# Four embedding tables read by two gathers per token, and weights laid out ahead of the kernel

## The chip, the cores and the metric

The kernel runs on one core of a Trainium2 chip. The metric is the device time of one execution in microseconds (us), here the median of three runs. A second, profiled execution gives the trace from which all rows below are read. Engines are named as in the profile: PE (TensorE, with PEld for its weight loads), DVE (VectorE), ACT (ScalarE), POOL (GpSimd) and SP (SyncE), which only issues DMAs.

## The reference

A small language-model tower over 16 x 256 = 4096 tokens, width 256: an adaptive embedding, full self-attention, a top-2 mixture of experts, linear attention, and a top-1 mixture of experts. Only the first step and the layouts of some weights are touched here:

```python
CUTOFF_ENDS = [0, 5000, 10000, 50000, 267735]      # widths of the four tables: 256, 64, 64, 16
flat = inp.reshape(-1)
out = jnp.zeros((flat.shape[0], D_PROJ), jnp.float32)
for i in range(4):
    l, r = (CUTOFF_ENDS[i], CUTOFF_ENDS[i + 1])
    mask = (flat >= l) & (flat < r)
    idx = jnp.clip(flat - l, 0, r - l - 1)
    e = jnp.einsum('nd,pd->np', embs[i][idx], projs[i])
    out = jnp.where(mask[:, None], e, out)
out = out * EMB_SCALE
```

A token therefore belongs to exactly one of the four tables. Ids are drawn evenly from 0 to 267693, so some 81 in 100 fall in the last, narrowest table, 15 in 100 in the third, and 2 in 100 in each of the first two.

## The kernel before

All tensors are f32, 128 partitions, and each engine runs a program of its own that is tied to the others by semaphores. The work comes in three stages: the front (embedding, softmax attention, routing for the first mixture), the first mixture of experts, and the middle (linear attention and the second mixture).

The front works on pairs of sequences, 512 tokens, four tiles of 128 tokens each, in eight pairs `j` = 0 to 7. For a pair:

- `index(j)` (L727, DVE) copies the pair's row numbers into `row_now`; `clear(j)` (L732) sets the token buffer `c.cat` (128 x 4 tiles x 512) to zero first.
- `gather(j)` (L469, POOL) issues 16 indirect DMAs, one for each of four tiles and four tables, into the columns of `c.cat` that belong to that table (0, 256, 320 and 384). A token's number is out of bounds for three of the four tables, and those are skipped, which is why the buffer has to be zero.
- `turn_rows(j, p)` (L509, PE) transposes two of the four tiles, p = 0 or 1, ACT copies them to `catT` (L647), `embed(j, p)` (L518, PE) multiplies by the projections, and ACT stores the hidden state (L652).
- `norm_x(j)` (DVE, from L267) normalizes, `turn_x` and `queries` (L535), `scores` (L544), `maxima` (L748, DVE), the exponentials (L688, ACT), `average` (L576), `project` (L586) and `add_norm` (L759, DVE) are the attention.
- `turn_x2`, `router` (L561), `choose` (L774) and `place` (to L355) route the pair one turn later, and `send(j)` (L480, POOL) issues eight indirect DMAs that scatter its rows to the mixture's buffer.

The order is written out by hand. In the turn of pair `j`, PE does queries(j), turn_rows(j+1, 0), scores(j), turn_rows(j+1, 1), turn_x2(j-1), embed(j+1, 0), router(j-1), embed(j+1, 1), average(j), project(j), turn_x(j+1), ranks(j-1). DVE does maxima(j), clear(j+2) with index(j+2), choose(j-1), norm_x(j+1), add_norm(j), place(j-1). POOL does gather 0, 1, 2 and then gather(j+2), send(j-1) by turns. `c.cat` exists once: it can be cleared when PE has transposed the pair before, and gathered into when it is clear.

Ahead of pair 0, DVE works out the row numbers (`setup`, L209 to L228, with a transpose on PE at L205), clears `c.cat` and the block `c.zeros`, and POOL makes constants (L180 to L199). PE transposes the weights that come in the other orientation (L626: the projections, `w_qkv`, `w_out`, `gate_w`, `b1`), and DVE copies the results out of PSUM (L834). When the first pair's gathers have landed, SP writes zeros over the mixture's 8 MB buffer (L448, eight DMAs of 1 MB) and then loads what later stages need, `omega` in 16 small DMAs (L458).

Of the kernel before, what the change touches and what calls it, by code (L numbers as in the profile page):

```python
# [31 lines left out]
P = 128  # L32
# [9 lines left out]
EMB_AT = [0, 256, 320, 384]  # L42
CAT = 512
# [19 lines left out]
FRONT_STEPS, LINEAR_STEPS, POST_STEPS = 79, 172, 21  # L63


def turn(j, p):
    return 2 * j + p + 1
# [96 lines left out]
def setup(nc, ctx, c, a):  # L164

    _, sem = scope(nc, ctx, "set")
    ids = c.small([TILES, P], I32)
    ids_f = c.small([TILES, P])
    idt = c.small([P, TILES])
    sel = [c.small([P, 4, TILES]) for n in range(2)]  # L170
    ids_loaded = sem("ids_loaded")
    ids_float = sem("ids_float")
    consts = sem("consts")
    ident_ready = sem("ident_ready")
    turned = sem("turned")
    def sync(sp):
        sp.dma_start(ids[:], a.x.rearrange("b (u p) -> (b u) p", p=P)).then_inc(ids_loaded, 16)

    def gpsimd(pool):
# [4 lines left out]
                           pattern=[[-1, P]], channel_multiplier=1).then_inc(ident_ready, 1)  # L184
        pool.iota(c.iota8[:], [[1, EXP]], base=0, channel_multiplier=0,
# [13 lines left out]
        pool.memset(c.omega[:], 0.0).then_inc(consts, 1)  # L199
        pool.wait_ge(consts, 12)  # L200

    def tensor(pe):
        pe.wait_ge(ident_ready, 1)
        pe.wait_ge(ids_float, 1)
        pe.transpose(c.bank[7][:, 0:TILES], ids_f[:], c.ident[0:TILES, 0:TILES]).then_inc(turned, 1)  # L205

    def vector(dve):
        step = Steps(dve, sem("dve"), c.passed)
        step(dve.memset(c.cat[:], 0.0))  # L209
        step(dve.memset(c.proj[:, :, EMB_AT[3] + EMB_D[3]:CAT], 0.0))  # L210
        step(dve.memset(c.base0[:], 0.0))
        step(dve.memset(c.base1[:], 0.0))
        dve.wait_ge(ids_loaded, 16)
        dve.tensor_copy(ids_f[:], ids[:]).then_inc(ids_float, 1)
        dve.wait_ge(turned, 1)
        step.run(dve.tensor_copy(idt[:], c.bank[7][:, 0:TILES]))

        for i in range(4):
            step(dve.tensor_scalar(sel[0][:, i, :], idt[:], float(CUTS[i]), None, ALU.is_ge))
            step(dve.tensor_scalar(sel[1][:, i, :], idt[:], float(CUTS[i + 1]), None, ALU.is_lt))  # L220
        step.wait()
        step.run(dve.tensor_tensor(sel[0][:], sel[0][:], sel[1][:], ALU.mult))
        for i in range(4):
            step(dve.tensor_scalar(sel[1][:, i, :], idt[:], -float(CUTS[i] + NOWHERE), None, ALU.add))
        step.wait()
        step.run(dve.tensor_tensor(sel[0][:], sel[0][:], sel[1][:], ALU.mult))
        step.run(dve.tensor_scalar(c.token_row[:], sel[0][:], float(NOWHERE), None, ALU.add))
        step.run(dve.memset(c.zeros[:], 0.0))  # L228
        dve.wait_ge(consts, 12)

    return sync, gpsimd, tensor, vector


# [132 lines left out]
def front(nc, ctx, c, a):  # L366
# [4 lines left out]
    row_now = small([P, 4, PT], U32)  # L371
# [11 lines left out]
    def sb(name, shape, dt=F32):  # L383
# [9 lines left out]
    SEMS = ("indexed cleared cat_turned catT_ready emb_ready h_ready x_ready x_kept x_turned xT_ready "  # L393
# [6 lines left out]
    first_weights = carve(c.y_area)  # L400
    wqkv = first_weights([P, 6, D])
    wout = first_weights([P, DC, D])
    gate_w = c.xT_area[0][0:EXP, 0:D]
    b1 = c.xT_area[0][0:EXP * HID0 // P, D:D + P]
    feature_tmp = [sb(f"feature_tmp{n}", [P, 2]) for n in range(4)]
    proj_loaded, attn_loaded, turn_loaded, nodes_loaded, late_loaded, rows_zeroed = (
        sem(n) for n in ("proj_loaded", "attn_loaded", "turn_loaded", "nodes_loaded", "late_loaded",
                         "rows_zeroed"))
    w_turned, w_moved = sem("w_turned"), sem("w_moved")

    jobs = [(c.projT[:, k, m * P:(m + 1) * P], c.proj[:, m, k * P:(k + 1) * P])
# [2004 lines left out]
```

## Time and profile before

| | us |
|---|---|
| runs (median of 3) | 1623.47 (1618.77 to 1624.58) |
| profiled execution | 1614.3 |
| its span, first to last instruction | 1612.7 |
| front, up to the first mixture's first multiplication | 0 to about 312 |
| mean granted TensorE clock | 0.960 |
| POOL busy with L469, 128 gathers | 129.1 |

The span is the time between the first and the last instruction; the execution has 1.6 us around it. A row of the timeline gives the start, the busy time, the engine, the source line and the operation, and in square brackets how long the engine was idle before and what released it. "issue" stands for time in which the engine waited for nothing that the profile shows.

### The profile page before, as it was taken

The numbers are of one execution on the slowest core, as the hardware profiler recorded it, in microseconds if no ns is written. First come the engines' busy times: TensorE is split into PE (matmuls) and PEld (weight loads), VectorE is DVE, ScalarE is ACT, GpSimd is POOL, SyncE is SP. The second block draws the span as 40 slices with busy tenths as digits, with TensorE's granted clock in tenths as the row PEclk, the third lists the DMA queues.
The fourth block names the chain that finished last, engine by engine and source line by source line (L and its number), as shares of the span: only waits on it lengthen the run. The fifth ranks groups of instructions, "written<-read, shape, count | busy, mean of one in ns | idle before, by whom it ended". The sixth has DMA issues, their size and how long they took to land.

```text
span 1612.7 us, 24307 instructions
## 1 busy us (share of the span) xinstructions
PE 1494.6 (93%) x7290; PEld 1079.0 (67%) x7291; DVE 793.3 (49%) x2536; ACT 586.4 (36%) x1110; POOL 500.7 (31%) x527
## 2 busy tenths in 40 slices
PE   3798989899999999999889999999999999998995
PEld 2687878567666676666566677676667676766763
DVE  5266556610000000001467788786778786636443
ACT  0243434331221212214343454544353534345553
POOL 5556675230000000003344133241323020025665
PEclk9899999899999999999989999997999999989998
DMA  3500110432432424323011210101011012125331
GB/s 115 176 4 32 40 39 19 154 110 82 135 108 85 159 81 133 111 85 105 30 36 41 91 40 27 40 32 36 27 40 57 10 40 79 60 73 157 96 91 43
DMA packets 78507, 117.77 MB, mean 73 GB/s; under 512 B 13448, under 2 KB 61169, under 8 KB 77394
## 3 DMA queue, kind: packets, MB, share of 16 engines
q1 hardware_dynamic: 60930, 80.56, 15.9%
q0 software_dynamic: 17488, 36.10, 6.8%
q8 instruction: 45, 0.74, 0.2%
q14 instruction: 44, 0.36, 0.1%
HBM read 80.54 MB, written 41.07 MB: 75 GB/s over the span
## 4 chain that ended last, share of the span: by engine, by line
PE 75%; DVE 8%; issue 8%; POOL 4%; DMA 2%; ACT 2%; POOLq 0%; DVEq 0%; ACTq 0%; SPq 0%
PE banks L1528 14%; PE banks L1517 14%; PE banks L1331 6%; PE banks L1343 4%; PE banks L1605 4%; PE banks L1379 4%; PE banks L1619 4%; PE banks L1358 4%; PE banks L1360 3%; PE banks L1359 3%; POOL lin_w_area L469 3%; PE banks L518 2%; PE banks L362 2%; PE banks L1388 2%; PE banks L1419 2%
## 5 line engine op out<-in xcount | busy, mean ns | idle before, releaser
L1528 PE MATMUL banks<-lin_w_area,all_big 128*128 128x256 f32 x1024 | 225.7, 381 | 2.4 <-ACT all_big L1806 0.7
L1517 PE MATMUL banks<-lin_xT_area,lin_w_area 128*128 128x512 f32 x512 | 225.2, 596 | 2.4 <-ACT lin_xT_area L1815 1.4
L1528 PEld LDWEIGHTS banks<-lin_w_area,all_big 128*128 128x128 f32 x1024 | 193.2, 190 | 32.6 <-issue 5.5
L1806 ACT ACTIVATE all_big<-banks,all_b1T 128x512 f32<-128x512 f32 x128 | 87.7, 687 | 319.7 <-PE banks L1517 319.6
L1682 ACT ACTIVATE lin_w_area<-banks,all_f_shift,all_f_scale 128x512 f32<-128x512 f32 x128 | 99.4, 777 | 269.8 <-PE banks L1331 269.8
L1517 PEld LDWEIGHTS banks<-lin_xT_area,lin_w_area 128*128 128x128 f32 x512 | 97.4, 191 | 118.4 <-issue 93.7
L469 POOL DMA_INDIRECT lin_w_area<-in_L_tok_emb_dram,lin_late_area x128 | 129.1, 1008 | 71.4 <-issue 43.7
L1971 DVE TENSOR_TENSOR lin_x_area<-banks,all_causal 128x768 f32<-128x768 f32 x128 | 122.0, 953 | 19.6 <-PE banks L1360 9.0
L1265 POOL DMA_DIRECT2D out_moe<-lin_y_area x16 | 12.3, 769 | 366.2 <-issue 366.2
L2209 DVE TENSOR_TENSOR lin_y_area<-banks,lin_b_area 128x256 f32<-128x256 f32 x64 | 27.2, 424 | 194.5 <-PE banks L1528 194.5
L1343 PEld LDWEIGHTS banks<-lin_w_area 64*128 64x128 f32 x512 | 41.8, 193 | 120.0 <-issue 97.7
L1964 DVE SCALAR_TENSOR_TENSOR lin_w_area<-lin_w_area,all_f_weight 128x512 f32<-128x512 f32 x128 | 115.8, 905 | 6.2
L1343 PE MATMUL banks<-lin_w_area 64*128 64x256 f32 x512 | 95.0, 445 | 17.1 <-DVE lin_x_area L1971 16.8
L2205 DVE COPY lin_xT_area<-banks 128x512 f32<-128x512 f32 x15 | 10.4, 691 | 202.9 <-PE banks L1506 202.9
L1358 PE MATMUL banks<-lin_vone,lin_x_area 128*128 128x17 f32 x512 | 101.1, 273 | 0.0
L1360 PE MATMUL banks<-lin_vone,lin_x_area 128*128 128x17 f32 x512 | 99.0, 269 | 0.0
L1359 PE MATMUL banks<-lin_vone,lin_x_area 128*128 128x17 f32 x512 | 98.3, 268 | 0.0
L1358 PEld LDWEIGHTS banks<-lin_vone,lin_x_area 128*128 128x128 f32 x512 | 79.6, 196 | 15.3 <-issue 1.6
L480 POOL DMA_INDIRECT rows_moe<-lin_late_area x64 | 62.9, 983 | 77.6 <-DVE lin_late_area L355 58.1
L1360 PEld LDWEIGHTS banks<-lin_vone,lin_x_area 128*128 128x128 f32 x512 | 81.0, 200 | 0.0
L1359 PEld LDWEIGHTS banks<-lin_vone,lin_x_area 128*128 128x128 f32 x512 | 80.4, 198 | 0.0
L1331 PE MATMUL banks<-lin_late_area,all_omega 128*128 128x512 f32 x128 | 73.1, 655 | 6.0 <-ACT lin_w_area L1684 4.1
(317 smaller groups left out, 2652.1 us busy)
## 6 DMA issues: line engine op xcount, KB each, us to landing
lin_w_area<-in_L_ffn_W_dram SPq DMA_DIRECT2D x32, 1024.0 KB, 8.0
rows_moe<-lin_w_area SPq DMA_DIRECT2D x8, 1024.0 KB, 10.8
lin_x_area<-rows_moe SPq DMA_DIRECT2D x16, 512.0 KB, 9.7
out_moe<-lin_y_area POOLq DMA_DIRECT2D x16, 512.0 KB, 8.9
lin_xn<-rows_moe SPq DMA_DIRECT2D x39, 128.0 KB, 2.1
all_big<-in_L_ffn_expert_w_dram SPq DMA_DIRECT2D x8, 512.0 KB, 7.7
lin_y_area<-all_h SPq DMA_DIRECT2D x8, 512.0 KB
lin_late_area<-in_L_ffn_expert_w_dram SPq DMA_DIRECT2D x8, 512.0 KB, 5.6
```

Source lines behind the costliest of these rows:

```text
L469: pool.indirect_dma_start(c.cat[:, n, EMB_AT[i]:EMB_AT[i] + EMB_D[i]], None, a.emb[i], bass.IndirectOffsetOnAxis(ap=row_now[:, i, n:n + 1] ...
L1331: pe.matmul(F_BANK, c.omega[:, g, :], zT[parity(q, u)][:, p, g // HALF, :], start=True, stop=True).then_inc(s["f_made"], 1)
L1343: pe.matmul(out[:, 0:T], f[r, T:T + P], f[r, 0:T], start=True, stop=True)
L1358: pe.matmul(out[0], at[:, hh, 0, :], v[:, p, 0, head, :], start=True, stop=True)
L1359: pe.matmul(out[1], at[:, hh, 1, :], v[:, p, 0, head, :], start=True, stop=False)
L1360: ins = pe.matmul(out[1], at[:, hh, 2, :], v[:, p, 1, head, :], start=False, stop=True)
L1517: ins = pe.matmul(H_BANKS[n % 2], W1[q][:, k, n * P:(n + 1) * P], mxT[q][:, k, :], start=k == 0, stop=k == DC - 1)
L1528: ins = pe.matmul(Y_BANKS[t % 2][:, 0:D], hT[q][:, k, t * P:(t + 1) * P], W2[q][:, k, :], start=k == 0, stop=k == HC - 1)
L1682: act.activation(ex[u % RING][:], F_BANK, ACT.Exp, scale=c.f_scale[:], bias=c.f_shift[:])\
L1806: act.activation(hT[q][:, n, :], H_BANKS[n % 2], ACT.Gelu, bias=c.b1T[:, bass.ds(e * HC + n, 1)])\
L1964: dve.scalar_tensor_tensor(feat[u % RING][:], ex[u % RING][:], c.f_weight[:], pr2[u % RING][:], ALU.mult, ALU.mult).then_inc(s["feat_ready ...
L1971: dve.tensor_tensor(attn[u % AT_RING][:].rearrange("p h b t -> p h (b t)"), a_banks(u)[:, :, 0:3 * P], c.causal[:].rearrange("p b t -> p ( ...
```

## The change

The second, third and fourth tables are laid end to end in one table of 99,434 rows of 64 floats. Four rows of the narrowest table share one such row. A token then needs two gathers: one from the first table into `c.wide` (valid for ids under 5000) and one from the joint table into `c.narrow` (always valid). Three DVE operations per pair (`spread`) multiply these by 0 or 1 (`c.tier`) into the columns of `c.cat`. The last table's 16 columns now take 64, one block of 16 for each of the four places in the row, and the projections carry the same 16 rows four times. `c.cat` needs no clearing for a pair. The row numbers and tiers are worked out from ids that come transposed, so the transpose on PE goes; the other weights come transposed too, so PE's transposes at L626 and DVE's copies at L834 go. `c.zeros` is set by POOL after the first pair's gathers. `omega` comes as one block.

```diff
     def vector(dve):                      # setup
         step = Steps(dve, sem("dve"), c.passed)
-        step(dve.memset(c.cat[:], 0.0))
-        step(dve.memset(c.proj[:, :, EMB_AT[3] + EMB_D[3]:CAT], 0.0))
         step(dve.memset(c.base0[:], 0.0))
         step(dve.memset(c.base1[:], 0.0))
+        step(dve.memset(c.token_row[:, :, TILES:TILES + PT].bitcast(I32), 0))
+        step(dve.memset(c.wide[:], 0.0))
         dve.wait_ge(ids_loaded, 16)
-        dve.tensor_copy(ids_f[:], ids[:]).then_inc(ids_float, 1)
-        dve.wait_ge(turned, 1)
-        step.run(dve.tensor_copy(idt[:], c.bank[7][:, 0:TILES]))
...
+        step(dve.tensor_copy(c.token_row[:, 0, 0:TILES], ids[:]))
+        step.run(dve.tensor_copy(ids_f[:], ids[:]))
+        step(dve.tensor_scalar(line[:], ids_f[:], -float(CUTS[1]), 0.0, ALU.add, ALU.max))
+        step.run(dve.tensor_scalar(packed[:], ids_f[:], -float(CUTS[3]), 0.0, ALU.add, ALU.max))
+        step(dve.tensor_copy(part[:], packed[:]))
+        step.run(dve.tensor_scalar(packed[:], packed[:], EMB_PACK.bit_length() - 1, None, ALU.logical_shift_right))
+        step.run(dve.tensor_copy(low[:], packed[:]))
+        step.run(dve.scalar_tensor_tensor(c.token_row[:, 1, 0:TILES], low[:], float(CUTS[3] - CUTS[1]), line[:],
+                                          ALU.add, ALU.min))
...
-        step.run(dve.memset(c.zeros[:], 0.0))
...
     def gpsimd(pool):                     # front
         def gather(j):
             wait_apart(pool, c.passed, s["indexed"], j + 1)
-            wait_apart(pool, c.passed, s["cleared"], j + 1)
             for n in range(PT):
-                for i in range(4):
+                for k, (buf, source, n_rows) in enumerate(((c.wide, a.emb, CUTS[1]), (c.narrow, a.table, EMB_ROWS))):
                     pool.indirect_dma_start(
-                        c.cat[:, n, EMB_AT[i]:EMB_AT[i] + EMB_D[i]], None, a.emb[i],
-                        bass.IndirectOffsetOnAxis(ap=row_now[:, i, n:n + 1], axis=0),
-                        bounds_check=CUTS[i + 1] - CUTS[i] - 1, oob_is_err=False).then_inc(gathered[n // TT], 16)
+                        buf[:, n, :], None, source, bass.IndirectOffsetOnAxis(ap=row_now[:, k, n:n + 1], axis=0),
+                        bounds_check=n_rows - 1, oob_is_err=False).then_inc(gathered[n // TT], 16)
...
-        with pool.Fori(0, 3) as j:
+        gather(0)
+        pool.memset(c.zeros[:], 0.0).then_inc(zeros_ready, 1)
+        with pool.Fori(1, 4) as j:
             gather(j)
         pool.wait_ge(rows_zeroed, 16 * (EXP * CAP * D // (2048 * P)))
-        with pool.Fori(1, PAIRS - 2) as j:
-            gather(j + 2)
+        with pool.Fori(1, PAIRS - 3) as j:
+            gather(j + 3)
             send(j - 1)
-        with pool.Fori(PAIRS - 3, PAIRS) as j:
+        with pool.Fori(PAIRS - 4, PAIRS) as j:
             send(j)
...
-            pe.wait_ge(gathered[p], (j + 1) * (16 * 4 * TT))
+            pe.wait_ge(s["spread"], turn(j, p))
...
+        def spread(j, p, n):
+            if not first(j):
+                dve.wait_ge(s["cat_turned"], turn(j - 1, 1))
+            for h in range(p, p + n // TT):
+                dve.wait_ge(gathered[h], (j + 1) * (16 * 2 * TT))
...
+            step(dve.tensor_tensor(c.cat[:, to, 0:EMB_AT[1]], c.wide[:, to, :],
+                                   c.tier[:, at, 0:1].to_broadcast([P, n, EMB_WIDE]), ALU.mult))
+            step(dve.tensor_tensor(
+                c.cat[:, to, EMB_AT[1]:EMB_AT[3]].rearrange("p n (i d) -> p n i d", i=2),
+                c.narrow[:, to, :].unsqueeze(2).to_broadcast([P, n, 2, EMB_D[1]]),
+                c.tier[:, at, 1:3].unsqueeze(3).to_broadcast([P, n, 2, EMB_D[1]]), ALU.mult))
+            step(dve.tensor_tensor(
+                c.cat[:, to, EMB_AT[3]:EMB_USED].rearrange("p n (k d) -> p n k d", k=EMB_PACK),
+                c.narrow[:, to, :].rearrange("p n (k d) -> p n k d", k=EMB_PACK),
+                c.tier[:, at, 3:3 + EMB_PACK].unsqueeze(3).to_broadcast([P, n, EMB_PACK, EMB_D[3]]), ALU.mult))
+            step.wait_apart()
+            dve.sem_inc(s["spread"], n // TT)
...
+        index(0)
+        c.tiers(dve, step)
+        for p in two:
+            spread(0, p, TT)
+        index(1)
...
-        clear(1)
         norm_x(0)
+        spread(1, 0, PT)
+        index(2)
         maxima(0)
-        clear(2)
+        spread(2, 0, PT)
+        index(3)
         norm_x(1)
         add_norm(0)
 
         def pair(j):
             maxima(j)
-            clear(j + 2)
+            spread(j + 2, 0, PT)
+            index(j + 3)
             choose(j - 1)
...
     def sync(sp):                         # front
-        for i in range(4):
-            sp.dma_start(c.proj[:, :, EMB_AT[i]:EMB_AT[i] + EMB_D[i]],
-                         a.proj[i].rearrange("(u p) d -> p u d", p=P)).then_inc(proj_loaded, 16)
+        sp.dma_start(c.projT[:], a.projT.rearrange("(k p) d -> p k d", p=P)).then_inc(proj_loaded, 16)
...
-        for h in range(HEADS):
...
+        for buf, src in ((c.wqkvT, a.w_qkvT), (c.woutT, a.w_outT), (c.gateT, a.gate_wT)):
+            sp.dma_start(buf[:], src.rearrange("(k p) n -> p k n", p=P)).then_inc(late_loaded, 16)
+        sp.dma_start(c.b1T[:], a.b1T).then_inc(late_loaded, 16)
+        sp.dma_start(c.omega[:], a.omega.rearrange("p (g m) -> p g m", m=P)).then_inc(late_loaded, 16)
```

With `spread` in place of `clear`, row numbers are copied one pair ahead: `row_now` of pair j+3 is written once pair j+2 has been spread, and POOL gathers one pair further ahead of its sends than before.

## Rows read from the trace of the kernel before

**Rows 1.** The page's first part: busy time, share of the span, instructions.
```profile
PE 1494.6 (93%) x7290; PEld 1079.0 (67%) x7291; DVE 793.3 (49%) x2536; ACT 586.4 (36%) x1110; POOL 500.7 (31%) x527
```
**Rows 2.** The waits, 0 to 310 us: total, times, longest.
```profile
POOL lin_w_area L469 <- issue: 43.7, 125, 6.5
...
PE banks L509 <- DMA lin_w_area<-in_L_tok_emb_dram,lin_late_area: 25.7, 5, 8.7
```
**Rows 3.** The timeline, 0 to 110 us: start, duration, engine, line, operation [idle before].
```profile
0.97 0.41 SPq L177 DMA_DIRECT2D lin_late_area<-in_x_dram  x1
...
3.62 0.94 POOL L199 MEMSET all_omega<- 128x1024 f32 x1
...
9.78 0.18 DVE L727 COPY lin_late_area<-lin_late_area 128x16 uint32<-128x16 uint32 x1
...
11.09 1.22 POOL L469 DMA_INDIRECT lin_w_area<-in_L_tok_emb_dram,lin_late_area  x1 [6.52 <-issue]
...
30.92 1.00 POOL L469 DMA_INDIRECT lin_w_area<-in_L_tok_emb_dram,lin_late_area  x1 [0.30 <-issue]
...
33.58 1.94 PE L509 MATMUL banks<-all_ident,lin_w_area 128*128 128x128 f32 x8 [8.69 <-DMA lin_w_area<-in_L_tok_emb_dram,lin_late_area]
```
**Rows 4.** The ids' load alone, from issue to landing.
```profile
DMA to landing us min/median/max: 1.7/1.7/1.7
```
**Rows 5.** The timeline of pair 0's turn, columns as before.
```profile
38.33 1.01 POOL L469 DMA_INDIRECT lin_w_area<-in_L_tok_emb_dram,lin_late_area  x1 [6.41 <-DVE lin_late_area L727]
...
55.43 5.59 PE L535 MATMUL banks<-all_big 128*128 128x256 f32 x16
...
57.96 1.00 POOL L469 DMA_INDIRECT lin_w_area<-in_L_tok_emb_dram,lin_late_area  x1 [0.30 <-issue]
...
67.16 1.06 PE L509 MATMUL banks<-all_ident,lin_w_area 128*128 128x128 f32 x8 [1.81 <-DMA lin_w_area<-in_L_tok_emb_dram,lin_late_area]
...
69.33 8.86 PE L518 MATMUL banks<-lin_w_area 128*128 128x256 f32 x32 [1.11 <-ACT lin_w_area L647]
...
79.06 1.41 DVE L267 BATCH_NORM_STATS2 lin_late_area<-all_h 128x6 f32<-128x256 f32 x4 [9.02 <-ACT all_h L652]
```
**Rows 6.** DMAs by line: the zeroing, and gathers issued 38 to 42 us; last, landing.
```profile
rows_moe<-lin_w_area SPq DMA_DIRECT2D x8, 1024.0 KB, 10.8
...
lin_w_area<-in_L_tok_emb_dram,lin_late_area POOLq DMA_INDIRECT x3, 6.9
```
**Rows 7.** PE's timeline, 95 to 330 us: queries of five pairs, the two late transposes.
```profile
118.13 3.71 PE L535 MATMUL banks<-all_big 128*128 128x256 f32 x16 [0.83 <-DVEq L763]
...
147.84 3.71 PE L535 MATMUL banks<-all_big 128*128 128x256 f32 x16 [0.94 <-DVEq L763]
...
159.91 1.94 PE L509 MATMUL banks<-all_ident,lin_w_area 128*128 128x128 f32 x8 [4.03 <-DMA lin_w_area<-in_L_tok_emb_dram,lin_late_area]
...
183.78 3.71 PE L535 MATMUL banks<-all_big 128*128 128x256 f32 x16 [0.95 <-DVEq L763]
...
213.49 3.72 PE L535 MATMUL banks<-all_big 128*128 128x256 f32 x16 [0.94 <-DVEq L763]
...
227.47 1.94 PE L509 MATMUL banks<-all_ident,lin_w_area 128*128 128x128 f32 x8 [5.94 <-DMA lin_w_area<-in_L_tok_emb_dram,lin_late_area]
...
251.69 3.72 PE L535 MATMUL banks<-all_big 128*128 128x256 f32 x16 [0.94 <-DVEq L763]
```
**Rows 8.** Busy time by stretch: us, engines, granted clock, DMA share, GB/s.
```profile
160.00:164.00 4.00, 4.00 (x18) 3.91 (x19) 1.42 (x2) 2.12 (x6) 3.07 (x4) 0.50 0.24 98
```
**Rows 9.** POOL's timeline, 95 to 320 us: the first send.
```profile
127.01 1.01 POOL L480 DMA_INDIRECT rows_moe<-lin_late_area  x1 [5.53 <-DVE lin_late_area L355]
```
**Rows 10.** DVE's timeline: clearing, choice of experts, and a 128x256 product beside sends.
```profile
98.41 1.39 DVE L732 MEMSET lin_w_area<- 128x1600 f32 x1 [0.27 <-issue]
...
104.11 0.19 DVE L774 TENSOR_TENSOR lin_late_area<-banks,all_br 128x32 f32<-128x32 f32 x1 [4.28 <-PE banks L561]
...
292.70 0.42 DVE L816 TENSOR_TENSOR lin_late_area<-all_tile_no,lin_late_area 128x256 f32<-128x256 f32 x1
```

More of the change, by code:

```diff
@@ L166, in setup @@
     _, sem = scope(nc, ctx, "set")
[L167 to L170, printed above, removed]
+    ids = c.small([P, TILES], I32)
+    ids_f, line, low, high, part = (c.small([P, TILES]) for n in range(5))
+    packed = c.small([P, TILES], I32)
     ids_loaded = sem("ids_loaded")
-    ids_float = sem("ids_float")
     consts = sem("consts")
     ident_ready = sem("ident_ready")
-    turned = sem("turned")
     def sync(sp):
-        sp.dma_start(ids[:], a.x.rearrange("b (u p) -> (b u) p", p=P)).then_inc(ids_loaded, 16)
+        sp.dma_start(ids[:], a.ids).then_inc(ids_loaded, 16)
     def gpsimd(pool):
@@ L370, in front @@
     small = c.small
-    row_now = small([P, 4, PT], U32)
+    row_now = small([P, 2, PT], U32)
     catT = carve(c.w1_area[1])
@@ L616, in pair @@
                 ranks(j - 1)
-        pe.wait_ge(proj_loaded, 16 * 4)
-        for n in range(0, len(jobs), 4):
-            if n == proj_jobs:
-                pe.wait_ge(turn_loaded, 16 * 4)
-            if n >= 28:
-                pe.wait_ge(w_moved, n - 24)
-            for k, (dst, src) in enumerate(jobs[n:n + 4]):
-                m = src.shape[0]
-                ins = pe.transpose(c.bank[n // 4 % 7][:, k * P:k * P + m], src, c.ident[0:m, 0:m])
-            ins.then_inc(w_turned, 1)
-        pe.wait_ge(w_moved, len(jobs))
         turn_rows(0, 0)
         turn_rows(0, 1)
+        pe.wait_ge(proj_loaded, 16)
         embed(0, 0)
@@ L2390, in _, with laid_out @@
             vector(dve, steps[0], end_front)
-_INS = ['x', 'L0_tok_emb_0', 'L0_tok_emb_1', 'L0_tok_emb_2', 'L0_tok_emb_3', 'L0_tok_proj_0', 'L0_tok_proj_1',
-        'L0_tok_proj_2', 'L0_tok_proj_3', 'L0_attn_QK', 'L0_attn_VO', 'L0_ffn_Wr', 'L0_ffn_br', 'L0_ffn_W1',
-        'L0_ffn_b1', 'L0_ffn_W2', 'L0_ffn_b2', 'L1_attn_w_qkv', 'L1_attn_b_qkv', 'L1_attn_w_out', 'L1_attn_b_out',
-        'L1_attn_omega', 'L1_attn_quad_nodes', 'L1_attn_quad_weights', 'L1_ffn_gate_w', 'L1_ffn_expert_w1',
+_INS = ['L0_tok_emb_0', 'L0_attn_QK', 'L0_attn_VO', 'L0_ffn_Wr', 'L0_ffn_br', 'L0_ffn_W1', 'L0_ffn_W2', 'L0_ffn_b2',
+        'L1_attn_b_qkv', 'L1_attn_b_out', 'L1_attn_quad_nodes', 'L1_attn_quad_weights', 'L1_ffn_expert_w1',
         'L1_ffn_expert_w2', 'L1_ffn_ln_gamma', 'L1_ffn_ln_beta']
+def laid_out(np, inputs):
+    of = {n: np.asarray(v) for n, v in inputs.items()}
+    out = {n: of[n] for n in _INS}
+    out["ids"] = of["x"].reshape(TILES, P).T
+    emb = [of[f"L0_tok_emb_{i}"].reshape(-1) for i in (1, 2, 3)]
+    fill = EMB_ROWS * EMB_ROW - sum(e.size for e in emb)
+    out["table"] = np.concatenate(emb + [np.zeros(fill, emb[0].dtype)]).reshape(EMB_ROWS, EMB_ROW)
+    proj = [of[f"L0_tok_proj_{i}"] for i in range(4)]
+    out["projT"] = np.pad(np.concatenate(proj[:3] + [proj[3]] * EMB_PACK, 1), ((0, 0), (0, CAT - EMB_USED))).T
+    out["w_qkvT"], out["w_outT"], out["gate_wT"] = (
+        of[n].T for n in ("L1_attn_w_qkv", "L1_attn_w_out", "L1_ffn_gate_w"))
+    out["b1T"] = of["L0_ffn_b1"].reshape(-1, P).T
+    omega = of["L1_attn_omega"]
+    blocks = np.zeros((P, HEADS // 2, 2, 2, NF // 2), omega.dtype)
+    for h in range(HEADS):
+        at = HD * (h % 8)
+        blocks[at:at + HD, h // 2, h % 2] = omega[:, h].transpose(1, 0, 2)
+    out["omega"] = blocks.reshape(P, -1)
+    return out
 def kernel(**inputs):
@@ L2407 @@
     arrays, args = {}, {}
-    for name in _INS:
-        arr = _np.ascontiguousarray(inputs[name])
+    for name, arr in laid_out(_np, inputs).items():
+        arr = _np.ascontiguousarray(arr)
         arrays[f"in_{name}_dram"] = arr
```

100 lines of the change are left out of this document (38 added, 62 removed).

## Prediction

> **What bounds the kernel now.** I read the page first. PE is busy 93% of the span [rows 1], so work taken off other engines pays only where PE stands still. Next I read the waits of the front, the only stage whose order the change touches. One stands out: PE's transposes of the token buffer waited 25.7 us, in five waits, for gathers to land [rows 2]. The 43.7 us of "issue" before POOL's gathers is the other half of the same story: 125 gaps, nearly all of 0.30 us, so that a gather takes 1.00 us busy and 1.31 us from start to start ((30.92 - 11.09) / 15 = 1.32 in rows 3; (57.96 - 38.33) / 15 = 1.31 in rows 5). Sixteen of them take 21 us of POOL per pair, eight sends take 8 x 1.3 = 10.5 us more, and the copies beside them bring it to 32 us.
>
> The timeline shows what that does. Queries of one pair to queries of the next take 147.84 - 118.13 = 29.7 us where no gather is late [rows 7]; three other turns of the front are the same within 0.3 us. POOL's 32 us do not fit in that. So every second turn is long: 183.78 - 147.84 = 35.9 and 251.69 - 213.49 = 38.2 us. Each has a late transpose in it, after 4.03 and 5.94 us of idle PE, and both transposes then run at half pace: 1.94 us where 1.06 us is the usual time [rows 5], at a granted clock of 0.50 [rows 7, 8], which is the 1.2 GHz level. From about 312 us on, nothing of the front is left, and the change touches only where some weights were loaded from.
>
> **The start.** Now: row numbers are copied at 9.78, the first gather starts at 11.09, the sixteenth at 30.92, and PE's second transpose at 33.58 [rows 3]. After: the ids land at 0.97 + 1.7 = 2.7 us [rows 3, 4]. The 128x2048 memsets, the PE round trip and the eight comparisons are gone; five dependent small DVE steps of 0.2 to 0.3 us and the index copy remain. POOL's constants, which end at 4.56 now, lose the 0.94 us of L199 [rows 3] and gain a smaller memset, so they end near 3.9. If DVE's casts have to wait for that, the index is copied at 5.1; if not, at 4.1. With the same 1.3 us from index to gather the first gather starts between 5.4 and 6.4. I take 6.0, a gain of 5.1. Eight gathers instead of sixteen: 8 x 1.31 = 10.5 gained. Against it stands `spread` of two tiles, 512 + 256 + 128 elements per partition, between landing and transpose. A 128x256 product of two SBUF inputs took 0.42 us and a 128x32 one 0.19 [rows 10], that is about 1.03 ns per element and 0.16 fixed: 1.4 us, less some overlap, plus 0.2 us of semaphores, 1.5 in all. Start: 5.1 + 10.5 - 1.5 = 14.1 us. The removed transposes at L626 and copies at L834 I cost at nothing: they lay under POOL's gathers. What is late next is still the gathers, and behind them the tiers (some 2 us of DVE, done by 9 us against a first landing at 12) and the feature constants of DVE (8.7 us, now after `spread`, at 19.4 to 28.2, under embed(0), which ends at about 32.5).
>
> **Pair 0.** The zeroing of 8 MB starts when the first gathers have landed: at about 18.3 instead of 33.5, since POOL's memset of `c.zeros` (1.9 us, twice L199's) follows gather(0). The second pair's gathers run inside the zeroing as they do now: index(1) comes after spread(0) at 19.7, gathers are issued from 20.8 to 30, and at the 6.9 us that gathers took to land there [rows 6] they are in at 37. norm_x(0) ends at 39.5, spread(1) at 42, PE wants it after queries(0) at 47. So the present late transpose (1.81 us of idle PE before 67.16), the late copy behind it and the cold embedding after it go [rows 5]: PE resumes the embedding 1.9 us sooner, and its 32 products take 7.4 instead of 8.86 us, 16 products of that shape taking 3.71 when warm [rows 7]. Gain 1.9 + 1.4 = 3.3 us. Gathers of pair 2 are issued from 43 to 52.5, land by 55 to 59, and spread(2) ends at 57.5 to 61.5. DVE's next work, norm_x(1), becomes possible at 79.06 - 14.1 - 3.3 = 61.7 [rows 5]. It is just covered; without cover each microsecond late costs one.
>
> **The later pairs.** POOL's load falls to 10.5 + 10.5 + 0.6 = 22 us in a turn of 29.7. gather(j+3) waits for index(j+3), that is for spread(j+2) early in turn j, and may queue behind a send. In the times of now: send(0) runs from 127.0 to 137.4, gather(5) then to 148, landed at 150.4, and DVE wants it after scores(3) at 157: 7 us spare. In later turns it is 7 to 8 us as well. The two long turns become 29.7: gain 6.2 + 8.5 = 14.7 us.
>
> DVE gets `spread` of four tiles for the memset: 1792 elements. By the slope above it costs 2.3 us; at 1.65 ns per element (0.42 / 256, no fixed part) 3.0; with its closing wait at most 3.4, where 1.39 was. Behind it choose(j-1), norm_x(j+1), add_norm(j) and place(j-1) are queued, but choose stood idle 4.28 us for the router's product [rows 10], which covers the 2 us. Without that cover it would cost 1 to 2 us a turn, 12 at most.
>
> The Trainium skill, page "SBUF — State Buffer", section "Who interferes with whom", says that a VectorE instruction with two SBUF inputs contends with a GpSimd instruction that reads SBUF, and that the one that started later waits for all of the other. If gathers and sends counted as such, each of the three products could wait a send's 1.0 us: 3 us more per `spread`, still within the 4.28 us, and about 1 us at the start, so 31.1 instead of 32.1. The row at 292.70 speaks against it: that product had two SBUF inputs and ran while sends were being issued, in 0.42 us.
>
> **Late loads.** Weights that now load early (1 MB) and 16 small `omega` DMAs are replaced by five DMAs behind the zeroing, about 1.6 MB in all. They end by about 47; their first reader comes after 300 us. Nothing waits.
>
> **Sum.** 14.1 + 3.3 + 14.7 = 32.1 us. Everything behind the front moves with it: the first mixture starts when send(5) has landed and its rows are loaded, and that hangs on DVE's place(5), so on the same chain. The profiled execution would go from 1614.3 to 1582.2 (span 1580.6). The median of the runs stands 9.2 us above the profiled execution, so on the scale of the runs it is 1623.5 - 32.1 = 1591.4 us.
>
> **The rivals.**
>
> *The traffic holds the gathers up (0.14).* If gathers of pair 1 don't get through at 6.9 us but only when the zeroing is done (it took about 24 us, so 18.3 + 24 = 42, up to 47 with the loads behind it), spread(1) ends at 49, 2 us after PE wants it; gathers of pair 2 land near 63, and spread(2), ending at 65.5, holds DVE's norm_x(1). Together about 5 us: 1596.5. For it: the last gather, issued at 57.96, took 9 us. Against it: the first ones, in the thick of it, took 6.9.
>
> *A warmer clock (0.07).* With PE's order shifted, queries(0) may run at 3.71 instead of 5.59 us and parts of the first embedding too: 2 to 5 us more, about 1588.
>
> *One wait moves to DVE (0.05).* A gather queued behind a late send makes `spread` late in two turns, with choose and norm_x behind it, and most of the 14.7 is lost: 1604.
>
> *The gathers become dearer; the other side (slower 0.03, no change 0.05).* Now a gather writes few rows: three tables of four skip a token. The narrow gather always writes 128 rows of 256 bytes, and if POOL's time went by rows written, the eight would not be cheaper. Call the extra x per gather. The start loses 8x; pair 0, where two sets run one behind the other, 16x less 4; and each of five later turns 8x less its 8 us of cover. The sum reaches the gain of 32 at about x = 1.15, a gather of 2.5 us from start to start; at x = 1.5 it is 12 + 20 + 20 = 52 and the time 1623.5 + 20 = 1643, slower than before. Against it: gathers of the last table, with 8 in 10 rows valid, and of the first, with 2 in 100, both take 1.00 us, and sends, 128 rows of 1 KB each, 1.01 [rows 9].
>
> That the change doesn't do what it says would show as more than 64 gathers; the loops in the diff leave no room for it.
>
> **Numbers.** Forecast 0.66: 1591, own range 1586 to 1596, since the runs before spread over 6 us and the start is open by 0.5 us either way. The range for 8 in 10 takes in the warm clock and the traffic: 1581 to 1603. It leaves out the dearer gathers and part of the moved wait. A difference of 0.5%, 8 us, is about what a measurement of this kernel can tell from none. Faster by more 0.92, within it 0.05, slower 0.03.
>
> **What would show it.** Right: 64 gathers of 1.0 us; the first near 6, PE's first queries near 41; turns of 29.7 us in all pairs from 2 on, and no wait of PE's transposes above 1 us; a `spread` of 2.3 us that nobody waits for but the first transposes; the first mixture starting near 280. Wrong: gathers over 1.3 us busy, a DVE wait for gathers in the turns, or a router-to-choose gap that is gone. If the front is 32 us shorter and the kernel is not, a later stage has changed, for which I have named no cause.

## The result and the profile after

The changed kernel took 1578.86 us in the median of four runs (1575.65 to 1584.07) beside 1624.03 us for the kernel before (1618.77 to 1629.87). The ratio is 0.9724 (0.9681 to 0.9767). Two later measurements of the same pair gave 0.9765 (0.9733 to 0.9798) and 0.9753 (0.9720 to 0.9787). The differences of the medians are 45.2, 39.1 and 38.1 us. The forecast was 1591.4 us in a range from 1581.0 to 1603.0. The direction was right and the time came out 12.5 us lower than forecast, 2 us below the range.

The page of the changed kernel, to be held against [rows 1]:

```profile
PE 1474.1 (94%) x7262; PEld 1064.6 (68%) x7263; DVE 789.7 (50%) x2531; ACT 585.9 (37%) x1110; POOL 440.8 (28%) x464
...
PEclk9999998999999999999979999998999999799998
```

PE is busy 20 us less. The 28 short transposes taken from it make 6.5 of that. Most of the rest is work that ran at the 1.2 GHz level before and runs at 2.4 GHz now: the mean granted clock over the front is 0.94 before and 0.97 after. POOL has 64 gathers instead of 128.

The waits of the front after, columns as in [rows 2]:

```profile
PE banks L495 <- DVEq L725: 17.6, 2, 14.3
...
DVE lin_w_area L714 <- DMA lin_late_area<-in_table_dram,lin_late_area: 14.4, 3, 6.5
```

PE's transposes of tokens (L495 now) wait twice, for the two halves of the first pair, and never again. DVE waits for gathers three times: twice at the start, and once for pair 2 (3.98 us), where nobody waits for DVE. A wait of DVE for gathers in a turn was on my list of signs of being wrong; it is there, and it was covered. The start and pair 0, to be held against [rows 3] and [rows 5]:

```profile
4.77 0.17 DVE L703 COPY lin_late_area<-lin_late_area 128x8 uint32<-128x8 uint32 x1
...
5.96 1.22 POOL L454 DMA_INDIRECT lin_w_area<-in_L_tok_emb_dram,lin_late_area  x1 [2.04 <-issue]
...
19.50 1.94 PE L495 MATMUL banks<-all_ident,lin_w_area 128*128 128x128 f32 x8 [3.25 <-DVEq L725]
22.64 9.02 PE L504 MATMUL banks<-lin_w_area 128*128 128x256 f32 x32 [1.21 <-ACT lin_w_area L623]
...
38.18 1.22 DVE L714 TENSOR_TENSOR lin_w_area<-lin_w_area,lin_late_area 128x1024 f32<-128x1024 f32 x1
...
40.21 5.32 PE L521 MATMUL banks<-all_big 128*128 128x256 f32 x16
...
51.85 7.17 PE L504 MATMUL banks<-lin_w_area 128*128 128x256 f32 x32 [1.11 <-ACT lin_w_area L623]
55.30 1.23 DVE L714 TENSOR_TENSOR lin_w_area<-lin_w_area,lin_late_area 128x1024 f32<-128x1024 f32 x1 [3.98 <-DMA lin_late_area<-in_table_dram,lin_late_area]
...
59.88 1.41 DVE L276 BATCH_NORM_STATS2 lin_late_area<-all_h 128x6 f32<-128x256 f32 x4 [2.01 <-ACT all_h L628]
```

And the turns, beside [rows 7]: the queries of four pairs, and the transposes that open the first mixture.

```profile
128.65 3.72 PE L521 MATMUL banks<-all_big 128*128 128x256 f32 x16 [0.94 <-DVEq L755]
...
158.36 3.71 PE L521 MATMUL banks<-all_big 128*128 128x256 f32 x16 [0.95 <-DVEq L755]
...
188.07 3.72 PE L521 MATMUL banks<-all_big 128*128 128x256 f32 x16 [0.94 <-DVEq L755]
...
217.77 3.72 PE L521 MATMUL banks<-all_big 128*128 128x256 f32 x16 [0.94 <-DVEq L755]
...
275.14 1.09 PE L1497 MATMUL banks<-all_ident,lin_x_area 128*128 128x128 f32 x8 [0.85 <-DMA lin_x_area<-rows_moe]
```

Every turn takes 29.7 us. The first mixture's first multiplication comes at 277.6, 34.4 us sooner than at 312.0. What lies behind it took 1296.4 us in this profile and 1300.7 in the one before.

### The profile page after: what moved, and what is told of

Same layout as the page of the kernel before. It is cut to its first block, busy times and chain, and to the rows that moved or that the text cites. A ratio compares the mean times of both kernels' runs of the same rounds, so it can differ in the third digit from the quotient of the medians.

```text
span 1574.0 us, 24133 instructions
## 1 busy us (share of the span) xinstructions
PE 1474.1 (94%) x7262; PEld 1064.6 (68%) x7263; DVE 789.7 (50%) x2531; ACT 585.9 (37%) x1110; POOL 440.8 (28%) x464
## 4 chain that ended last, share of the span: by engine, by line
PE 82%; DVE 8%; issue 5%; ACT 3%; POOL 1%; DMA 1%; DVEq 0%; POOLq 0%; ACTq 0%; SPq 0%
PE banks L1519 14%; PE banks L1508 14%; PE banks L1322 6%; PE banks L1610 5%; PE banks L1596 4%; PE banks L1334 4%; PE banks L504 4%; PE banks L1370 4%; PE banks L1349 4%; PE banks L1351 3%; PE banks L1350 3%; PE banks L1379 2%; PE banks L521 2%; PE banks L562 2%; PE banks L1410 2%
## 5 line engine op out<-in xcount | busy, mean ns | idle before, releaser
L464 POOL DMA_INDIRECT rows_moe<-lin_late_area x64 | 66.3, 1036 | 119.4 <-DVE lin_late_area L364 101.0
L1349 PEld LDWEIGHTS banks<-lin_vone,lin_x_area 128*128 128x128 f32 x512 | 79.5, 196 | 15.2 <-issue 1.3
L1610 PE MATMUL banks<-lin_late_area,lin_w_area 128*128 x312 | 74.6, 390 | 2.2 <-ACT lin_w_area L1866 2.1
```

The source lines that it names most:

```text
L1349: pe.matmul(out[0], at[:, hh, 0, :], v[:, p, 0, head, :], start=True, stop=True)
L1610: ins = pe.matmul(y_bank[q][:, 0:D], hidT[q][:, k, :], W2r[:, bass.ds(e[q] * HC1 + k, 1), :], start=k == 0, stop=k == HC1 - 1)
```

## The experiments

The runs behind the first measurement came in three groups, each with its own runs of the kernel before beside it (medians of 1618.9, 1615.1 and 1616.9 us). "Mixture at" is the start of the first mixture's first multiplication, "behind it" the span from there to the end.

| kernel | ratio (interval) | mixture at | behind it |
|---|---|---|---|
| before | | 312.0 | 1300.7 |
| before_again | 1.0008 (0.9981 to 1.0036) | 311.8 | 1306.1 |
| before_third | 1.0000 (0.9976 to 1.0023) | 312.8 | 1298.1 |
| after | 0.9724 (0.9681 to 0.9767) | 277.6 | 1296.4 |
| after_again | 0.9765 (0.9733 to 0.9798) | 278.0 | 1298.5 |
| after_third | 0.9753 (0.9720 to 0.9787) | 278.4 | 1298.9 |
| weights_only | 0.9982 (0.9952 to 1.0013) | 314.3 | 1307.6 |
| half_gathers | 0.9785 (0.9752 to 0.9817) | 281.5 | 1304.4 |
| gathers_twice | 0.9998 (0.9975 to 1.0020) | 309.0 | 1305.6 |
| spread_twice | 0.9802 (0.9758 to 0.9845) | 280.0 | 1298.0 |
| warm | 0.9758 (0.9726 to 0.9790) | 278.3 | 1298.6 |
| after_delayed | 0.9911 (0.9877 to 0.9945) | 303.6 | 1295.0 |
| after_gap | 0.9800 (0.9766 to 0.9834) | 280.4 | 1300.8 |
| early_embed | 0.9734 (0.9698 to 0.9770) | 275.1 | 1298.2 |

### One part alone: the weights

Projections, `w_qkv`, `w_out`, `gate_w`, `b1` and `omega` as in the change, everything else as before.

```diff
-        pe.wait_ge(proj_loaded, 16 * 4)
-        for n in range(0, len(jobs), 4):
...
-        pe.wait_ge(w_moved, len(jobs))
         turn_rows(0, 0)
         turn_rows(0, 1)
+        pe.wait_ge(proj_loaded, 16)
```

> The kernel before with only the weights laid out ahead (projections, w_qkv, w_out, gate_w, b1, omega); four gathers and the clearing stay. My prediction priced this part at nothing: it lies under POOL's gathers. So the first gather at 10.8 to 11.1, late transposes in two pairs as before, first mixture at 311 to 312, ratio 0.999 to 1.000. Rival: the transposes of weights, or omega's 16 small DMAs in the way of the second pair's gathers, hold part of what the prediction missed: late transpose of pair 1 gone, first mixture at 307 to 309, ratio 0.996 or lower.

Measured: 0.9982 (0.9952 to 1.0013), no difference. The mixture stood at 314.3, later than the 311 to 312 expected. The gathers began 0.9 us sooner, and that was given back in the turn of pair 0. The larger late loads now stand behind the zeroing, and the second pair's gathers, issued from 50 to 62 us, took 9.9 to 11.2 us to land, where those issued from 50 to 59 us took 8.4 to 9.8 before. Its transposes waited 3.99 us, against 1.81, 2.70 and 3.21 in the three profiles of the kernel before. The late transposes of the two long turns are still there. PE's timeline:

```profile
54.56 5.56 PE L510 MATMUL banks<-all_big 128*128 128x256 f32 x16
...
68.44 1.81 PE L484 MATMUL banks<-all_ident,lin_w_area 128*128 128x128 f32 x8 [3.99 <-DMA lin_w_area<-in_L_tok_emb_dram,lin_late_area]
...
162.39 1.94 PE L484 MATMUL banks<-all_ident,lin_w_area 128*128 128x128 f32 x8 [4.18 <-DMA lin_w_area<-in_L_tok_emb_dram,lin_late_area]
```

So the 27 transposes and 27 copies that this part removes really were free (the 28th transpose, that of the row numbers, stays in this run). "Late loads: nothing waits" holds for the whole change. For this part by itself it may not: the late transpose grew, but by less than 1 us beyond the scatter of the kernel before.

### One part alone: half the gathers

```diff
-                for i in range(4):
+                for i in (0, 3):
                     pool.indirect_dma_start(
```

> The kernel before with the gathers of the first and the last table alone (tokens of the second and third table get zeros, so that part of the computation is left out); clearing, order of work and weights stay as they were. If POOL's time in gathers is the cause of the gain, this alone brings most of it: first pair 10.5 us earlier, no late transposes, turns of 29.7 us: first mixture near 312 - 10.5 - 3.3 - 14.7 = 283.5, ratio 0.980 to 0.984 (0.977 if later stages gain too). Rival (the early row numbers, the spreading into place and gathering one pair further ahead are what takes the waits out): late transposes stay in some turns, first mixture at 290 to 302, ratio 0.986 to 0.993.

The kernel leaves out the second and third table; the rest of the computation runs on as before. Measured: 0.9785 (0.9752 to 0.9817), mixture at 281.5, every turn from pair 1 on 29.5 to 29.7 us. With the old order of work, the old clearing, the old start at 11 us and the old weights, the gathers' number alone brings 30.5 of the 34.4 us of the front. The rival, that early row numbers and gathering ahead are needed, falls as a need; the next run shows that they would have done a part of it too.

### The changed kernel with the old load on POOL

```diff
-                for k, (buf, source, n_rows) in enumerate(((c.wide, a.emb, CUTS[1]), (c.narrow, a.table, EMB_ROWS))):
+                for k, (buf, source, n_rows) in 2 * tuple(enumerate(((c.wide, a.emb, CUTS[1]),
+                                                                     (c.narrow, a.table, EMB_ROWS)))):
+                    if k == 0:
+                        again = not again
+                    if not again:
+                        buf = spare[k]
```

> The changed kernel with every gather issued a second time, into a buffer that nobody reads: POOL's load is that of before, all else is as changed. My prediction's model with x = 1.31: the start loses 10.5, pair 0 another 17, the five turns 2.5 each, first mixture at 277.6 + 40 = 317 and ratio near 1.00. Rival (order matters more than load): DVE's waits are covered, the start alone loses 10.5, first mixture at 288 to 292, ratio 0.983 to 0.987.

Measured: 0.9998 (0.9975 to 1.0020), mixture at 309.0, where 317 was expected. The ratio met its forecast although the front did not, since the part behind the front was 1305.6 us in this profile, 9 more than in that of the changed kernel. The columns of the rows are those of PE's timeline:

```profile
51.68 5.58 PE L529 MATMUL banks<-all_big 128*128 128x256 f32 x16
63.94 1.94 PE L503 MATMUL banks<-all_ident,lin_w_area 128*128 128x128 f32 x8 [6.68 <-DVEq L733]
...
97.47 4.89 PE L529 MATMUL banks<-all_big 128*128 128x256 f32 x16
...
128.14 3.72 PE L529 MATMUL banks<-all_big 128*128 128x256 f32 x16 [0.83 <-DVEq L763]
157.84 3.72 PE L529 MATMUL banks<-all_big 128*128 128x256 f32 x16 [0.94 <-DVEq L763]
```

The first queries stand at 51.68 instead of 40.21, 11.5 us later, where my model had 8x = 10.5. Pair 0's turn, 51.68 to 97.47, is 45.8 instead of 29.2 us: 16.6 more, where the model had 16x - 4 = 17. But the later turns lost 3 us together and not 12: 29.7 us in most, with the same 32 us of POOL per turn that gave turns of 35.9 and 38.2 before. The reason is the order. Before, gather(4) had its index at 129.3, stood behind send(0) until 137.5, and its tokens were wanted from 151.4 on. Now it is gather(5) that stands behind send(0), and its tokens are wanted a whole turn later. The lookahead of one pair absorbs 2.3 us of overload per turn until the front is over. It is there because the gathers now write buffers of their own, which are free as soon as `spread` has read them, while `c.cat` still waits for PE. So the load alone takes the two long turns away (half_gathers), and the earlier order with its buffers takes away nearly all of them at the old load. The change has both, and my sum credited the load alone. That it is the order and not another part of the change that does this here is read from the times above; no run has the old kernel with the new order alone.

### The spreading made twice

```diff
+            for again in range(2):
+                if again:
+                    step.wait()
                 step(dve.tensor_tensor(c.cat[:, to, 0:EMB_AT[1]], c.wide[:, to, :],
```

> The changed kernel with the three products of each spread made twice: 2.5 us more of DVE in every turn and 1.5 us twice at the start. By the 4.28 us in which DVE waited for the router's product, the turns stay at 29.7 us: first mixture 1.5 to 2 us later than 277.6, at 279 to 280, ratio as the changed kernel's plus 0.001. Rival (DVE is the next bound of the front, the cover is used up): each turn longer by 1 to 2 us, first mixture at 287 to 294, ratio plus 0.006 to 0.010.

Measured: mixture at 280.0, turns 29.4 to 29.7 us, ratio 0.9802 (0.9758 to 0.9845). The front is 1.6 to 2.4 us longer than in the changed kernel's profiles, and at the first queries it is already 0.7 to 1.6 us behind; six turns took 2.5 us more of DVE and are no longer than without it. The idle time ahead of the choice of experts (L766, waiting for the router's product) covers it, as the prediction said: over the eight pairs it fell from 29.1 to 18.7 us. The ratio rose by more than the 0.001 expected; its interval takes that in.

### A filled PE ahead of pair 0

```diff
+        def busy(n):
+            for _ in range(n):
+                pe.transpose(c.bank[7][:, 0:P], c.ident[:], c.ident[:])
+
+        busy(36)
         turn_rows(0, 0)
         turn_rows(0, 1)
...
         embed(0, 1)
+        busy(24)
         turn_x(0)
```

> The changed kernel with 36 transposes of the identity ahead of the first tokens and 24 before the first pair's queries, into a bank that is not in use: they fill PE's idle time. If the granted clock there follows what PE did just before, embedding and queries of pair 0 run at full rate: 9.0 to 7.3, 5.3 to 3.7 us and the transposes 1.9 to 1.0, and the first mixture starts 3 to 5 us sooner, at 273 to 275; ratio lower by 0.002 to 0.003. Rival: no gain, or a loss where the filler itself is late, first mixture at 277 to 280.

Measured: 0.9758 (0.9726 to 0.9790), no gain, mixture at 278.3. The filler left gaps of 3.9 to 5.6 us ahead of the three points, and there the multiplications were as slow as without it: 9.27 us for the embedding and 5.45 for the queries. It did not reach far enough to count against the idea of a warm start; it shows that this much filling doesn't help.

### The embedding of the first tile brought forward

```diff
         turn_rows(0, 0)
-        turn_rows(0, 1)
         pe.wait_ge(proj_loaded, 16)
-        embed(0, 0)
+        embed_tile(0, 0)
+        turn_rows(0, 1)
+        embed_tile(0, 1).then_inc(s["emb_ready"], 1)
         embed(0, 1)
```

> The changed kernel with the first pair's order on PE altered: the first tile is embedded while the other two tiles are still being gathered (their transposes go into banks 6 and 7). PE works from 17.4 us on instead of waiting to 22.6: embedding of pair 0 done at 28.5 instead of 31.7, everything after it 2 to 3 us sooner, first mixture at 274.5 to 275.5, ratio lower by 0.002.

```profile
14.19 1.94 PE L498 MATMUL banks<-all_ident,lin_w_area 128*128 128x128 f32 x8 [14.19 <-DVEq L737]
17.33 3.75 PE L610 MATMUL banks<-lin_w_area 128*128 128x256 f32 x8 [1.21 <-ACT lin_w_area L635]
20.88 1.92 PE L498 MATMUL banks<-all_ident,lin_w_area 128*128 128x128 f32 x8
22.58 2.26 PE L610 MATMUL banks<-lin_w_area 128*128 128x256 f32 x8
24.68 3.62 PE L507 MATMUL banks<-lin_w_area 128*128 128x256 f32 x16
```

Measured: mixture at 275.1, 2.5 to 3.3 us sooner than in the changed kernel's three profiles. This is the best version here: 1575.11 us in the median of six runs, beside 1578.88 for the changed kernel in the same group. The ratios, 0.9734 and 0.9753, can't be told apart; the gain rests on the trace.

### The part behind the front

The front explains 34.4 of the 38 to 45 us that the medians differ by. Four runs ask for the rest.

> The kernel before, unchanged, as a second look at it. Theory A (the change acts on the front alone; what the later stages gave in the two profiles, 4.3 us, and the distance between a profile and the median are scatter of the granted clock): ratio 1.000 within 0.3%, the first mixture's first multiplication at 312.0 within 0.7 us, and the time from there to the end, 1300.7 us in the first profile, several us off that in this one. Theory B (the change also speeds up the later stages): the same ratio, but the time behind the front again 1300.7 within 1 us.

> The changed kernel, unchanged. Theory A: ratio to the kernel before 0.975 to 0.980 (front alone: 34.4 of 1624 us is 0.979), first multiplication of the first mixture at 277.6 within 0.7, and the rest, 1296.4 in the first profile, anywhere between 1293 and 1303. Theory B: ratio 0.972, the rest again 1296.4 within 1 us.

> The kernel before once more, on another day's chip, for the part behind the front. So far that part took 1300.7 and 1306.1 us in its profiles (1307.6 with the weights laid out ahead, 1305.6 with the gathers doubled), and 1296.4, 1298.5, 1295.0, 1298.0 and 1298.6 in the changed kernel and its near relatives. Theory A (scatter of the granted clock): this one may fall anywhere from 1294 to 1308. Theory B (a real difference of 4 to 8 us): 1300 to 1308.

> The changed kernel once more. Theory A: the part behind the front anywhere from 1294 to 1308. Theory B: 1294 to 1299. The front as before within 0.7 us: first mixture at 277 to 278.5. Ratio 0.972 to 0.979.

In three profiles each, the part behind the front took 1300.7, 1306.1 and 1298.1 us in the kernel before and 1296.4, 1298.5 and 1298.9 in the changed one: means of 1301.6 and 1297.9, ranges that overlap. The first two of each looked like a real difference; the third of before, 1298.1, is below two of after. Theory B, 1300 to 1308 for that profile, missed. The rows below are PE's over that part, in the first profile of each kernel: stretch and length, busy time with instructions, granted clock, DMA share, GB/s.

```profile
312.00:1612.00 1300.00, 1246.55 (x6034) 0.96 0.23 74
```

```profile
277.60:1574.00 1296.40, 1240.35 (x6034) 0.97 0.24 74
```

PE's busy time for the same 6034 instructions was 1246.6, 1251.0 and 1243.8 us before and 1240.4, 1243.7 and 1243.0 after. Its idle time there did not fall: 54 to 55 us before, 55 to 56 after. So whatever is real in the 3.7 us is the rate at which PE ran, not a wait. Two theories were tried on it. One is that the moment matters at which the later stages run, since that is 34 us earlier now:

```diff
+        for n in range(16):
+            sp.dma_start(ids[:], a.ids).then_inc(delayed, 16)
+            sp.wait_ge(delayed, 16 * (n + 1))
         sp.dma_start(ids[:], a.ids).then_inc(ids_loaded, 16)
```

> The changed kernel with 16 loads of the ids one behind the other ahead of everything, so that the front starts some 32 to 36 us later and the later stages stand at the same times as before the change. Theory A: everything is later by just that, the time behind the front stays in 1293 to 1303, ratio 0.993 to 1.000. Theory C (the later stages' clock depends on when they run): the rest goes back to about 1300.7 and the ratio to 1.000 or over.

The delay came out smaller than meant, 26 us (1.6 us for each load), so the ratio, 0.9911, is below the 0.993 to 1.000 expected. The part behind the front took 1295.0, the least of all. Theory C falls. The other is that PE's idle time ahead of the mixture matters, which was 1.86, 2.42 and 1.57 us in the three profiles before and 0.85, 1.55 and 0.65 after:

```diff
         sp.wait_ge(c.front_sent, 16 * 2 * PT * (PAIRS - 2))
+        sp.dma_start(c.gamma[:], rows(a.gamma)).then_inc(gap_made, 16)
+        sp.wait_ge(gap_made, 16)
         load_x(0, 0)
```

> The changed kernel with one more load (gamma again) between the landing of the rows and their first load, so that PE stands idle 2 to 3 us more ahead of the first mixture, as it stood longer there before the change. Theory D (the idle time ahead of the mixture costs more than itself: a stretch of half clock right behind it, and others later): mixture at 280 to 281, a half-clock stretch 10 us into it, the part behind the front 1300 to 1307, ratio up by 0.004 or more. Theory A: mixture at 280 to 281, the rest in 1294 to 1303, ratio up by 0.001 to 0.003.

PE now stood idle 3.91 us at that point (its timeline in after_gap):

```profile
277.72 1.31 PE L1500 MATMUL banks<-all_ident,lin_x_area 128*128 128x128 f32 x8 [3.91 <-DMA lin_x_area<-rows_moe]
```

The first multiplications of the mixture then ran in part at half clock. The next rows are PE's busy time by stretch: length, busy time, granted clock, DMA share, GB/s. First the changed kernel, from the first multiplication on, then after_gap, from 2.4 us ahead of it:

```profile
277.60:288.00 10.40, 9.88 (x30) 1.00 0.53 180
```

```profile
278.00:290.00 12.00, 10.62 (x25) 0.72 0.63 213
```

And the same stretch of the kernel before, where 1.86 us of idle time preceded it:

```profile
312.00:322.00 10.00, 9.48 (x22) 0.84 0.52 179
```

In its profile after_gap is 3.9 us longer than after_third: 2.0 us of later start and 1.9 us behind it, where the mixture's first 16 multiplications took 9.68 us instead of 7.37. The medians are 7.3 us apart (ratio 0.9800 against 0.9753; each interval is 0.0034 either way, so the size is rough), and what makes up the rest no row shows. Theory D is borne out in kind, at this one point: the idle time was paid for twice, once as idle time and once as a stretch at 1.2 GHz behind it. That idle times further on cost more too is not shown. The kernel before had such a stretch behind its wait in two of its three profiles, where the first eight multiplications took 5.30 and 5.08 us instead of 3.67, and the changed one in none. Over the three profiles that is 1.0 us of the remainder in the mean. Of the 14 profiles, the five with 1.67 to 3.91 us of idle PE ahead of the mixture have the stretch, and the nine with 0.65 to 1.57 us do not.

## Why the prediction was right and wrong

**The step that failed** is the last one of the sum: "The median of the runs stands 9.2 us above the profiled execution, so on the scale of the runs it is 1623.5 - 32.1 = 1591.4 us." The changed kernel's median stood 3.2 us above its profiled execution, and that makes 6.0 of the 12.5 us. The mechanism, fewer and earlier gathers, was right, and its sum missed by 2.3 us. The rest, 4.3 us in this pair of profiles, came from behind the front, where the sum had nothing.

**The start** was forecast at 14.1 us and brought 15.2 (queries of pair 0 at 40.21 instead of 55.43). The first gather began at 5.96 where I had 6.0, and PE's second transpose at 19.50 where I had 19.5. Most of the extra microsecond is the first embedding, 9.02 instead of 9.91 us. The other two pairs of profiles give 15.0 and 13.3 us, so the agreement to 1 us is in part luck.

**Pair 0** was forecast at 3.3 and brought 4.0: its turn is 29.24 instead of 33.19 us. In the other two pairs of profiles it is 6.1 and 5.9, because the kernel before had longer turns there, 35.3 and 35.4 us. The gathers landed in time through the zeroing (7.0 to 7.3 us from issue to landing for those issued from 20 to 30 us; 6.9 was assumed). The cover for spread(2) that I called "just" was there: DVE stood idle for 2.01 us behind it. The rival of traffic fell with that.

**The long turns** were forecast at 14.7 and brought 14.8. The number was right and its ground incomplete, as gathers_twice shows: at the old load the changed kernel's turns are only 3 us longer together. In the other two pairs of profiles the turns from pair 1 on gave 13.0 and 14.4.

**DVE's cost** was right: 1.22, 0.68 and 0.42 us for the three products, 2.3 in all, and spread_twice shows the cover.

**The price of a gather** was the other side's rival, and it did not come: the wide gather, with 2 rows in 100 written, took 1.006 us in the median, and the narrow one, which writes all 128, took 1.004. The threshold that I gave, x = 1.15, was too low (my own terms give 8x + 16x - 4 + 5(8x - 8) = 32 at x = 1.19): at x = 1.31 the doubled kernel was still no slower than before. The term that failed in it is the later turns' 8x less 8, for the reason above.

**The skill's rule on the shared port** I weighed on the wrong engine. The row at 292.70 shows that DVE's product is not lengthened: it began 0.11 us behind a send and took 0.42 us, as without one. The loser is POOL. The changed kernel's timelines of POOL and of DVE:

```profile
109.11 1.74 POOL L464 DMA_INDIRECT rows_moe<-lin_late_area  x1 [0.30 <-issue]
...
138.81 1.96 POOL L464 DMA_INDIRECT rows_moe<-lin_late_area  x1 [0.30 <-issue]
...
168.51 1.93 POOL L464 DMA_INDIRECT rows_moe<-lin_late_area  x1 [0.30 <-issue]
```

```profile
108.75 1.23 DVE L714 TENSOR_TENSOR lin_w_area<-lin_w_area,lin_late_area 128x1024 f32<-128x1024 f32 x1 [0.29 <-issue]
...
138.66 1.23 DVE L714 TENSOR_TENSOR lin_w_area<-lin_w_area,lin_late_area 128x1024 f32<-128x1024 f32 x1 [0.17 <-issue]
...
168.32 1.22 DVE L714 TENSOR_TENSOR lin_w_area<-lin_w_area,lin_late_area 128x1024 f32<-128x1024 f32 x1
```

A send that starts 0.15 to 0.36 us behind the wide product takes 1.7 to 2.0 us instead of 0.98; no send of the kernel before took over 1.02. In four turns one send each met a product, and each was lengthened by 0.76 to 0.98 us, nearly what was left of the product, 0.87 to 1.08 us. In spread_twice, with two wide products a turn, it is two sends a turn. The Trainium skill, page "SBUF — State Buffer", section "Who interferes with whom", says that the instruction that starts later is the one that waits. For POOL behind DVE the trace agrees. For DVE behind POOL it does not: besides the row at 292.70, in gathers_twice a wide product began 0.11 us behind a send and took its usual 1.23 us (its timelines of POOL and of DVE):

```profile
170.48 1.00 POOL L472 DMA_INDIRECT rows_moe<-lin_late_area  x1 [0.30 <-issue]
```

```profile
170.59 1.23 DVE L722 TENSOR_TENSOR lin_w_area<-lin_w_area,lin_late_area 128x1024 f32<-128x1024 f32 x1 [2.88 <-DMA lin_y_area<-in_table_dram,lin_late_area]
```

It cost nothing here, since POOL has room.

**What the range missed.** Of the 12.5 us, the front is 2.3 (15.2 + 4.0 + 14.8 + 0.4 at the mixture's start, against 32.1). In the first pair of profiles the part behind the front gives 4.3 more; over three profiles each it is 3.7, where those of the kernel before alone differ by 8. "Everything behind the front moves with it" holds for the waits there, and PE ran a little faster in the changed kernel's profiles. The remaining 6.0 us is the step to the scale of the runs. I carried the distance of one profile to a median of three runs over as if it were a property of the kernel. It was 9.2 us for before and 3.2 for after; in the repeated measurements of the kernel before, the profiled execution stood 0.6 us above the median once and 3.2 below it once. In the three later groups the kernel before stood at 1618.9, 1615.1 and 1616.9 us, with single executions from 1609.1 to 1635.6, and the changed kernel, in two of them, at 1579.8 and 1578.9, from 1575.1 to 1582.4. The three runs that the forecast was anchored to, 1618.8 to 1624.6, all lay above the middle of that or at it: their median lay some 5 to 8 us above those three. Nothing on record gives a reason, and I take it for chance. The same sum without the 9.2 us gave 1582.2 us, which is 3.3 above the median measured and 6.5 above the profiled execution. The range should have had 5 us more on the lower side for this alone.

**One more statement of the prediction does not hold:** that nothing of the front is left from about 312 us on. The router's product of a late pair runs at 323.94 and the last send starts at 346.8 in the kernel before; in the changed one the last send starts at 310.8, 33 us behind the mixture's start instead of 35. That enters no term of the sum.

What stays open is whether the last 2 to 3 us behind the front are real, and why. The stretches at half clock in the linear attention differ from profile to profile of the same kernel (23.9 us or 13.7 at its start in two profiles of before), and nothing that the change touches was found to move them.

## What to carry to other kernels

When a serial queue feeds a pipeline, write its load per turn beside the turn's length, and then ask separately for which turn each item is wanted. Here either a smaller load or one more turn of lookahead removed most of the stall, and a sum that credits one of them should say what the other would have done alone. Idle time of PE can cost its own length and a stretch at half clock behind it, as after_gap shows, so look at the granted clock behind a wait before pricing it by the waits' table. And a single profile's distance to the runs' median is noise to be put into the range, not a constant to be added.

## What the runs showed of the hardware

- An indirect DMA of 128 rows costs POOL 1.00 us and 1.31 us from start to start, whether it writes 2 or 3 rows of 1 KB (2 in 100), or 128 rows of 256 bytes; sends of 128 rows of 1 KB cost 0.98. The number of instructions is the price.
- A DVE product with two SBUF inputs that starts just ahead of an indirect DMA on POOL lengthens that DMA from 0.98 to as much as 1.96 us, and is not lengthened itself. A product that starts just behind one is not lengthened either (1.23 us, gathers_twice).
- Gathers take 2.5 us from issue to landing in the median and 7.0 beside 8 MB of writes from another queue. The zeroing, begun at 18 us, never stopped them.
- With 3.91 us of idle PE ahead of the mixture instead of 0.65, the granted clock was 0.72 over 12 us from 2.4 us ahead of its first multiplication, and the profiled execution was 3.9 us longer, of which 2.0 were later start.
